# Two software-pipelined attention stages written out slot by slot, instead of looped, on every engine

## The edit

The loops of both stages, and the loop that issues the loads of `attend_layer0`, become Python loops: the same steps in the same order are emitted for every slot, with constants in place of registers. Nothing else is changed.

```diff
@@ attend_layer0, slots()
-            peeled = 6
-            for s in range(peeled):
-                slot(*groups(s), s % 2, s // 2)
-            pairs = (G - 1 - peeled) // 2
-            with eng.Fori(0, pairs) as i:
-                for s in (peeled, peeled + 1):
-                    slot(*(i * 2 + g for g in range(s + 1, s - 7, -1)), s % 2, i + s // 2)
-            for s in range(peeled + 2 * pairs, G + 6):
+            for s in range(G + 6):
                 slot(*groups(s), s % 2, s // 2)
@@ attend_layer0, loads
-            with sp.Fori(1 + E, G // 2 - 1) as i:
+            for i in range(1 + E, G // 2 - 1):
@@ self_layer1, slots()
-            with eng.Fori(1, 6) as i:
+            for i in range(1, 6):
                 for j in range(4):
                     slot(i * 4 + (5 + j), (5 + j) % 2, False, False, True, j, i)
```

## The program it belongs to

```python
x = x + _L0_xattn_ref(_layernorm(x), ctx_1024, 32, ...)   # top-32 of 257 keys, width 128
x = x + _L0_attn_ref(_layernorm(x), ...)                  # 16 heads of 8, rotary
x = x + _L0_ffn_ref(_layernorm(x), ...)                   # 8 experts, top 1 with a capacity
x = x + _L1_xattn_ref(_layernorm(x), ctx_1024, ctx_1024, ...)   # 16 heads of 8
x = x + _L1_attn_ref(_layernorm(x), ...)                  # rms norm, 16 heads of 64
x = x + _L1_ffn_ref(_layernorm(x), ...)                   # 8 experts, top 2
```

## Baseline

| | before |
|---|---|
| median of 3 runs | 1530.01 us (1525.52 to 1532.6) |
| profiled execution, time | 1529.64 us |
| its span | 1527.9 us |
| PE busy | 1337.1 us (88%) |
| DVE busy | 1058.1 us (69%) |
| ACT busy | 810.0 us (53%) |
| POOL busy | 687.7 us (45%) |
| from 102 to 325 us: PE, DVE busy | 196.70 and 200.03 of 223.00 us |
| from 1100 to 1290 us: PE, DVE busy | 185.08 and 149.19 of 190.00 us |
| instructions in the trace | 42239 |
| instruction queues q8 and q14 | 82 and 62 packets, 1.34 and 0.50 MB |

### Profiler output for the unedited kernel

The page is one execution under the profiler, slowest core; times in us unless marked ns, Lnnn a source line. Parts: engine busy times, 40 slices in busy tenths (PEclk is TensorE's granted clock), DMA queues, the critical chain, the costliest instruction groups (busy, mean ns, idle before and its releaser), DMA issues. The chain is left out here.

```text
span 1527.9 us, 42239 instructions
## 1 busy us (share of the span) xinstructions
PE 1337.1 (88%) x14710; PEld 1024.5 (67%) x14710; DVE 1058.1 (69%) x3440; ACT 810.0 (53%) x2400; POOL 687.7 (45%) x1302
## 2 busy tenths in 40 slices
PE   3888888878899789999999999969999999985980
PEld 2666666655677657777777777747777777764960
DVE  3899999955613268888888888856777777774433
ACT  2555666643233358888888888834444343422640
POOL 1455555531157524444544544432324343445773
PEclk9999999997899979999999999989999999996995
DMA  6655633301011222222222222200000000002425
GB/s 188 192 176 172 224 120 117 120 2 56 15 31 39 83 79 72 80 81 69 79 81 68 82 79 68 75 3 1 1 5 13 12 14 10 14 24 74 114 79 171
DMA packets 78432, 113.92 MB, mean 75 GB/s; under 512 B 12481, under 2 KB 55754, under 8 KB 78161
## 3 DMA queue, kind: packets, MB, share of 16 engines
q1 hardware_dynamic: 70352, 97.93, 19.9%
q0 software_dynamic: 6784, 12.06, 2.5%
q10 hardware_dynamic: 1152, 2.10, 0.4%
HBM read 78.95 MB, written 35.00 MB: 75 GB/s over the span
## 5 line engine op out<-in xcount | busy, mean ns | idle before, releaser
L1823 ACT ACTIVATE c_pr<-c_pS,c_nm 128x257 f32<-128x257 f32 x512 | 235.9, 474 | 76.0 <-DVE c_nm L1953 76.0
L1953 DVE TENSOR_REDUCE c_nm<-c_pS 128x1 f32<-128x257 f32 (+1 forms) x384 | 173.4, 507 | 30.8 <-PE c_pS L1692 30.8
L2283 ACT ACTIVATE s_k<-s_pK 128x512 f32<-128x512 f32 x128 | 76.4, 597 | 178.2 <-PE s_pK L2180 178.2
L2180 PEld LDWEIGHTS s_pK<-s_hT,AH 128*128 128x128 f32 x1024 | 124.1, 195 | 21.4 <-ACT s_k L2283 18.2
L2180 PE MATMUL s_pK<-s_hT,AH 128*128 128x128 f32 x1024 | 137.7, 284 | 0.5 <-ACT s_hT L2278 0.5
L1696 PE MATMUL c_pT<-cst,c_pr 128*128 128x128 f32 x1024 | 133.7, 274 | 0.0
L2201 PE MATMUL s_pM<-BH,s_uT 128*128 128x128 f32 x1024 | 121.7, 278 | 1.5 <-DVE LG L2435 1.5
L2201 PEld LDWEIGHTS s_pM<-BH,s_uT 128*128 128x128 f32 x1024 | 118.7, 195 | 1.9 <-DVE LG L2435 1.9
L1696 PEld LDWEIGHTS c_pT<-cst,c_pr 128*128 128x128 f32 x1024 | 116.9, 142 | 0.4 <-issue 0.4
L1962 DVE COPY c_prT<-c_pT 128x512 f32<-128x512 f32 x128 | 88.5, 691 | 24.0 <-PE c_pT L1696 23.8
L1823 ACT ACTIVATION_READ_ACCUMULATOR c_pr<-c_pS,c_nm 128x1 f32 x512 | 103.8, 203 | 0.0
(11 more groups left out here) (386 smaller groups left out, 3321.9 us busy)
## 6 DMA issues: line engine op xcount, KB each, us to landing
rows_in<-c_blank SPq DMA_DIRECT2D x32, 520.0 KB, 3.3
a_ctxT<-in_ctxT SPq DMA_DIRECT2D x32, 514.0 KB, 3.6
c_ctxT<-in_ctxT SPq DMA_DIRECT2D x128, 128.5 KB, 2.2
a_ctxN<-in_ctxR SPq DMA_DIRECT2D x32, 512.0 KB, 4.3
f_hb<-rows_in SPq DMA_DIRECT2D x39, 130.0 KB, 2.6
f_w<-in_f_w SPq DMA_DIRECT2D x16, 256.0 KB, 3.5
a_ctxL<-in_ctxL SPq DMA_DIRECT2D x128, 16.0 KB, 3.7
f_w<-in_f_w SPq DMA_DIRECT2D x16, 128.0 KB, 3.4
```

The costliest lines, as they stand in the source:

```text
L1823: act.activation(pr[:, b % 2, c, :], pS[:, c, 0:S], ACT.Exp, bias=nm[:, c:c + 1], accum_out=den[:, b % 2, c:c + 1]).then_inc(e_ready.sem, 1)
L1953: dve.tensor_reduce(nm[:, c:end], pS[:, c:end, 0:S], AX.X, ALU.max, negate=True).then_inc(max_ready.sem, 1)
L2180: mm = pe.matmul(pK[:, c % 2, i, :], AH[:, c * HK + i, :], hT[:, p, :], start=True, stop=True)
```

## Forecast, written ahead of the run

DVE was taken to bound layer 0's attention and PE layer 1's self-attention. Gains of 8.6 and about 2 us, together 10.6, bring 1530.0 to 1519.4 us; about 1.5 us off for holes gives 1521, range 1511 to 1533.

## Measured

Run time stayed within half a per cent, down by 0.42%.

| | before | after |
|---|---|---|
| median of 22 runs | 1529.88 us (1523.77 to 1534.29) | 1522.94 us (1516.22 to 1529.13) |
| ratio, 95% interval | | 0.9958 (0.9944 to 0.9972) |
| profiled execution, time and span | 1529.64 and 1527.9 us | 1518.31 and 1516.5 us |

By the ratio the kernel got faster by 0.42%, which is 6.4 us of 1529.88, between 4.3 and 8.6 us by the interval; the two medians stand 6.9 us apart. The two profiled executions stand 11.4 us apart, because a single execution also carries what PE's clock did in it (granted 0.954 before and 0.957 after) and other noise.

The account below looks back on a forecast made before the run.

Parts of the forecast that it names:

- Each slot comes down from 9.31 to 8.95 us, and 24 of them give 8.6 us: Layer 0 attention loop: written-out slots match the full slot behind the loop, 0.36 us less each over 12 passes of two.
- Bound by DVE, with a wait for PE: Layer 0 attention: DVE busy 200.03 of 223.00 us; the long slot holds a 0.26 us wait for PE and a bubble.
- Five passes of layer 1 give about 2 us, since ACT comes late out of its own branch: Layer 1 self-attention, bound by PE: where a pass begins, PE waits 0.43 us more for ACT; unrolling removes this.
- Code without loops must be loaded as it runs; 1.5 us for holes: Written-out code in both layers may leave engines waiting for late instructions; about 1.5 us taken off the gain.
- The example of a hole: Written-out slot ahead of layer 1's loop: PE idle 2.55 us, charged to a DVE product, perhaps late instructions.
- The strongest way to the other side: Layer 0: instruction loads queue behind data loads; 22 holes cost 56 us, giving 1575 us; slower by over 0.5% had 0.10.
- the layer 1 term: Layer 1 self-attention loop written out: about 2 us gained over five passes from PE's shorter wait for ACT.

## Afterwards

### Why the prediction was right, and where it was wrong

The forecast was 1521 us, in a range from 1511 to 1533; measured were 1522.94 us. The gain, 0.42%, falls into the class "within 0.5%", to which the prediction gave 0.33, and not into "faster by over 0.5%", to which it gave 0.57. The main cause is the end of a pass of layer 0's loop, on PE and DVE together. Two looped slots took 18.62 us and two written-out ones take 17.88 us; with PE and DVE alone written out the pair took 17.87 us too, and the kernel was 0.47% faster (ratio 0.9953, interval 0.9930 to 0.9975), as the whole change was by 0.42% (0.9958). Of the 0.74 us of a pair, 0.56 us come at the end of the pass (slots of 9.59 against 9.03 us) and 0.09 us in each of the two slots. With four looped slots to a pass the end cost 0.46 us (9.49 against 9.03 us), and the four took 36.69 us in place of 37.24.

- **"Each slot comes down from 9.31 to 8.95 us, and 24 of them give 8.6 us": right in kind and size.** The slots measure 8.94 us. The stretch that holds the 24 slots fell from 223.45 to 216.42 us, which is 7.0 us net. With the slots that had holes put back to 8.94 us it is 9.0 us. Some 0.3 us of that were not in the forecast: the first end of a pass, 9.88 us, was longer than the later ones. The prediction could read this from the kernel before alone, since one full slot stood written out behind the loop.
- **"Bound by DVE, with a wait for PE": half of it.** The prediction did not say which engine's branch costs. PE's costs it 0.40 us and DVE's 0.29 us, side by side. With PE alone written out a pair gained 0.46 us, with DVE alone 0.24 us, with both 0.75 us. Busy shares would have pointed to DVE; the larger part is PE's.
- **"Five passes of layer 1 give about 2 us, since ACT comes late out of its own branch": wrong.** With layer 1 alone written out the kernel took 1531.51 us (ratio 1.0012, interval 0.9987 to 1.0037), and its stretch 333.35 us in place of 332.99. By the trace the wait is that of the routing batch of four groups: two pairs of matmuls on PE in front of the keys, 0.47 us, in every fourth slot. No kernel left them out, so the run shows only that the branch is not the cause. The loop's body was four slots too. The trace of before could have told: the first long slot that follows a batch, 11.03 us, ran from the last written-out group to the first looped one. It had no end of a pass in it, and it had these matmuls. Written out, four slots even take 0.09 us more (42.87 in place of 42.78 us).
- **"Code without loops must be loaded as it runs; 1.5 us for holes": there were holes, 2.0 us in this execution.** The written-out stretch has a slot of 9.25 us, three of 9.13 us within it, and one of 10.04 us: 0.3 + 3 x 0.2 + 1.1 = 2.0 us over the 8.94 us of the rest. In the last one PE stops inside one step, between two matmuls with no wait of the kernel between them (PE in the kernel after):

```profile
183.07 0.63 PE L425 MATMUL a_pU<-a_ctxN,a_prT 128*32 128x128 f32 x13
184.41 0.41 PE L425 MATMUL a_pU<-a_ctxN,a_prT 128*32 128x128 f32 x3 [0.72 <-issue]
```

  The same slot held 1.1 us in the change and 2.0 us with PE alone written out, where PE stopped for 1.57 us between the same two matmuls. It held 0.3 us with PE and DVE, and nothing in the kernel with all of layer 0 written out; each is one execution. The 0.2 us of every fifth slot came in all kernels in which DVE's list was written out and not in that with PE alone, so they belong to DVE's list. Writing out DVE's list alone brought 8 more packets on q14, 0.07 MB for 22 more slots of code, which is an estimated 15 KB in five slots. That both are late code is inferred from place and regularity, not shown. The Trainium skill, "Runtime: NRT & Kernel Launch", section "Instruction fetch mechanics", says that the code memory is refilled in blocks of 16 KiB and that crossing a block is mostly hidden; the trace agrees with "mostly", if the holes are late code: with layer 0 alone written out 40 more packets came (184 in place of 144), and the holes in its stretch came to 0.9 us there and to 2.0 us in the change.
- **The example of a hole, 2.55 us ahead of the loop in layer 1, was not evidence.** That slot took 12.8 us in the kernel before, in the change, and with layer 1 alone written out, so the change did not touch it. The trace of before shows what ran there, first on DVE and then on POOL:

```profile
1073.58 2.67 DVE L225 TENSOR_SCALAR s_n_h<-X,s_n_mv,s_n_rstd 128x128 f32<-128x128 f32 x1
...
1072.55 3.61 POOL L2341 TENSOR_TENSOR b_of<-s_b,s_group 128x2048 f32<-128x2048 f32 x1
```

  DVE's step took 2.67 us, the longest of 60 such steps in this stretch (median 0.34 us), and it ended at 1076.25 us, right behind POOL's product (1076.16). `s_xn`, for which PE waits, comes behind it on DVE. The kernels with layer 1 written out show the same pair (2.65 and 2.67 us on DVE, 3.61 us on POOL). So the hole is a slow DVE step beside a large POOL product, and the trace gives no sign of late code there. That the product slows DVE is inferred, as no run moved it away.
- **The strongest way to the other side, loads of code behind the data's loads, did not happen.** The DMA share in the stretch of the 24 slots was 0.53, and the holes came to 2.0 us, not 56.

The sum as it came out: 9.0 us gross in layer 0, less 2.0 us of holes, less 0.5 us in layer 1, is 6.5 us; the ratio gives 6.4 (fitted at equal granted clock, 6.7 +-0.8 with two standard errors). The forecast gain was 9.0 us, and nearly all of the 2.6 us between them is the layer 1 term, +2 us forecast and -0.5 us measured. That term was small beside layer 0's, so its failure left the time in the range. That the 1.5 us for holes came near is luck, since the hole that they were drawn from was something else.

### What to carry to other kernels

A software pipeline over several engines, as this one, pays for a loop mainly once a pass, on the path where the engines' branches meet: compare the last written-out slot with the looped ones in the trace before unrolling, and multiply by the passes. The engines whose lists are off that path need not be written out (ACT, POOL and the loads cost nothing here), and a body twice as long already gave over a third of the gain per slot (0.27 of 0.74 us a pair). Before a long slot is put down to the branch, look at whether something else has the loop's period, such as work in batches of the same size; a long slot outside the loop tells the two apart.

### What the runs showed of the hardware

- The end of a pass cost PE 0.40 us and DVE 0.29 us here, the loop's register work included. The Trainium skill, "Advanced Engine Details and Errata", section "Control Flow Timing", has 108 ns for a compare-and-branch. That is 27% of what the traces show for the end of a pass on PE and 37% of it on DVE; no run here measured a bare branch.
- The Trainium skill, "Runtime: NRT & Kernel Launch", section "Instruction fetch mechanics", says that a taken branch whose target has left the window of two pages stalls for a load of that page. The traces do not show such loads: with PE's list alone written out, q8 brought 109 packets in place of 82, some 27 more for 22 more slots of code. Had PE's looped body been loaded anew in each of its 12 passes, the count before would not have been lower by that. With a looped body of four slots q8 brought 84 packets, so that body, twice as long, was not loaded anew in each pass either. DVE's list alone left q8 at 82 and took q14 from 62 to 70 packets.
- The first end of a pass cost more than the later ones wherever DVE was looped: 9.88 against 9.59 us in the kernel before, 9.79 against 9.49 us with a body of four slots, 9.67 against 9.25 us with PE alone written out. With DVE alone written out it did not (9.40 against 9.44 us). Why is open.
- A DVE step of 0.34 us took 2.67 us beside a POOL product of 3.61 us over 128x2048 elements.
- Executions with different granted clocks differ by more than this change brings: the kernel before took 1522.99 us at 0.959 and 1536.06 us at 0.946. Where a profile shows it, it lies in stretches at the lower of the two levels (1.2 GHz). In the kernel with layer 0 alone written out, the first 12 us of layer 1's self-attention had a granted clock of 0.72 (0.50 of full speed from 1020 to 1023 us), and the second slot took 12.46 us; in the change the clock was 1.00 there, and that slot took 9.78 us.
